# Look-ups of a deformable convolution as four 64x64 tiles of the array, into two PSUM banks

**Trace summary.** The page is one execution under the profiler, slowest core; times in us unless marked ns, Lnnn a source line. Parts: engine busy times, 40 slices in busy tenths (PEclk is TensorE's granted clock), DMA queues, the critical chain, the costliest instruction groups (busy, mean ns, idle before and its releaser), DMA issues.

```text
span 1585.7 us, 60317 instructions
## 1 busy us (share of the span) xinstructions
PE 1285.4 (81%) x26320; PEld 1163.7 (73%) x26320; DVE 1021.9 (64%) x2361; ACT 893.2 (56%) x1950; POOL 758.1 (48%) x728
## 2 busy tenths in 40 slices
PE   3673999999999899999999997595777777773593
PEld 1563899998999899988999997384665666663483
DVE  3851977869778779778598773165566656552164
ACT  1541667667666667665776762252677666451351
POOL 2376675757775767767767732202500020202155
PEclk9897899999999999999999998697789768675797
DMA  5788115121243222261211113611322221211400
GB/s 173 119 285 259 49 55 107 51 65 51 59 97 67 57 60 57 57 117 48 66 40 52 50 28 123 191 34 47 92 57 72 60 79 52 78 47 53 158 25 28
DMA packets 216203, 129.44 MB, mean 82 GB/s; under 512 B 129506, under 2 KB 197673, under 8 KB 214644
## 3 DMA queue, kind: packets, MB, share of 16 engines
q1 hardware_dynamic: 192644, 77.87, 19.2%
q0 software_dynamic: 23296, 47.71, 10.5%
HBM read 86.90 MB, written 48.21 MB: 85 GB/s over the span
## 4 chain that ended last, share of the span: by engine, by line
PE 65%; issue 11%; DVE 8%; SPq 7%; ACT 4%; DMA 2%; POOL 2%; POOLq 0%; DVEq 0%; ACTq 0%
PE S L1443 20%; PE LK L1454 19%; PE S L1573 4%; SPq L522 3%; PE PX L1424 2%; PE PX L1586 2%; PE S L1632 2%; POOL xbuf L626 2%; PE OF L1586 1%; PE OF L1416 1%; ACT arena L1354 1%; PE VX L1618 1%; PE RT L1664 1%; SPq L524 1%; SPq L462 1%
## 5 line engine op out<-in xcount | busy, mean ns | idle before, releaser
L639 POOL DMA_INDIRECT weights<-grid,rank x576 | 606.1, 1052 | 293.8 <-issue 171.9
L1443 PE MATMUL S<-arena 32*32 32x96 f32 x16512 | 390.5, 248 | 45.0 <-issue 25.7
L1443 PEld LDWEIGHTS S<-arena 32*32 32x32 f32 x16512 | 359.7, 108 | 68.1 <-issue 38.6
L1454 PE MATMUL LK<-arena 128*128 128x128 f32 x3072 | 352.2, 275 | 3.5 <-issue 1.9
L1454 PEld LDWEIGHTS LK<-arena 128*128 128x128 f32 x3072 | 348.0, 192 | 5.2 <-issue 2.1
L1210 ACT ACTIVATE arena<-S 128x480 f32<-128x480 f32 (+1 forms) x432 | 233.2, 563 | 113.0 <-PE S L1443 109.6
L626 POOL DMA_INDIRECT xbuf<-pay,slots x64 | 64.4, 1006 | 297.5 <-DVE rs_m L877 128.9
L1191 ACT ACTIVATE arena<-arena 128x1280 f32<-128x1280 f32 x96 | 129.0, 1343 | 43.7 <-DVE arena L828 43.7
L1199 ACT ACTIVATE arena<-arena,small 128x640 f32<-128x640 f32 x192 | 150.3, 853 | 0.0
L828 DVE TENSOR_TENSOR arena<-small,PX 128x1280 f32<-128x1280 f32 x96 | 147.6, 1579 | 0.0
L841 DVE TENSOR_TENSOR arena<-arena 128x640 f32<-128x640 f32 x96 | 83.7, 872 | 53.8 <-ACT arena L1195 51.9
(11 more groups left out here) (223 smaller groups left out, 1988.5 us busy)
## 6 DMA issues: line engine op xcount, KB each, us to landing
arena<-vpad SPq DMA_DIRECT2D x320, 40.0 KB
grid<-pay SPq DMA_DIRECT2D x4, 2592.0 KB
weights<-grid,rank POOLq DMA_INDIRECT x576
grid<-vdr SPq DMA_DIRECT2D x64, 128.0 KB, 3.7
xbuf<-first_row SPq DMA_DIRECT2D x1, 5330.0 KB, 58.8
arena<-xbuf SPq DMA_DIRECT2D x8, 650.0 KB, 8.8
vdr<-arena SPq DMA_DIRECT2D x32, 128.0 KB, 1.8
arena<-vdr SPq DMA_DIRECT2D x32, 128.0 KB
```

Of the source, the lines that this page charges most:

```text
L639: pool.indirect_dma_start(out=slabs[m % RING][:, k * PATCH:(k + 1) * PATCH], out_offset=None, in_=grid[0:(t // TB + 1) * GS * PATCHES, :], ...
L1443: ins = pe.matmul(S1[k % 3][i, (t - t0) * n:(t - t0 + 1) * n], left[h][i, t - a, :], right[h][i, t - a, :, :].rearrange("p s x -> p (s x)" ...
L1454: ins = pe.matmul(LK[:, (u % 4) * P:(u % 4 + 1) * P], vblk[s][:, x_, :], lane[:, x_, :], start=(x_ == 0), stop=(x_ == W - 1))
```

**Old kernel.**

- median of 3 runs: 1593.7 us
- profiled execution: 1587.51 us (span 1585.7 us)
- TensorE matmuls busy: 1285.4 us (81%)
- VectorE busy: 1021.9 us (64%)
- ScalarE busy: 893.2 us (56%)
- GpSimd busy: 758.1 us (48%)
- chain that ended last: PE 65%, of it L1443 20% and L1454 19%

**Computes.**

```python
v = (x @ v_w + v_b).reshape(b, h, w, G, C)              # G, C, K = 8, 32, 9
deform = (x @ qd_w + qd_b).reshape(b, h, w, G, K, 2)
scale = (x @ qs_w).reshape(b, h, w, G, K, 1) + dscale
deform = (deform + prior) * sigmoid(scale) * 6.0
weights = (x @ qw_w + qw_b).reshape(b, h, w, G, K)
samp = ...                       # 4 corners at (px, py), bilinear, zero outside
out = einsum('bhwgkc,bhwgk->bhwgc', samp, weights).reshape(b, h, w, G * C)
return out @ out_w + out_b
...
x = x + conv(layernorm(x)); x = x + moe(x); x = x + attention(x); x = x + moe(x)
```

**Patch.**

`look` uses two diagonal 64x64 blocks of `vblk` instead of the whole matrix, and puts even and odd x in different column halves of the array: the tile at row half r and column half c takes groups 2r and 2r+1 and x = c, c+2, ... Row half 0 accumulates in `LK`, row half 1 in `S1[2]`, which is also one of the three banks of `first`; even x is in PSUM partitions 0 to 63, odd x in 64 to 127. ScalarE copies two results of each unit, and the third chunk of the next `first` waits for the copy from `S1[2]`. `project` contracts over both halves with the rows of `out_w` laid out twice (`ow2`), which sums even and odd x: two matmuls in the place of one for each looked-up set. `ow2` is loaded by two more DMAs, `ow` by one smaller. The sampled tiles double in size and move to a free gap of the arena.

```diff
+HALF = P // 2
...
-        ow = sb("ow", [P, 2, D])
+        ow = sb("ow", [P, D])
+        ow2 = sb("ow2", [P, 2, 2, D])
...
-                (ow[:, :, :], out_w.rearrange("(n p) d -> p n d", p=P)),
+                (ow[:, :], out_w[P:2 * P, :]),
+                (ow2[0:HALF, :, :, :], out_w.rearrange("(s r i) d -> i s r d", s=2, i=HALF)),
+                (ow2[HALF:P, :, :, :], out_w.rearrange("(s r i) d -> i s r d", s=2, i=HALF)),
...
-                a.activation(samp0[:, j, :] if s == 0 else samp1[n % 2], LK[:, (u % 4) * P:(u % 4 + 1) * P], ACT.Copy)\
-                    .then_inc(*lk_s.step("lk"))
+                to = samp0[:, j, :, :] if s == 0 else samp1[n % 2]
+                a.activation(to[:, 1, :], S1[2][:, 0:P], ACT.Copy).then_inc(*lk_s.step("lk1"))
+                a.activation(to[:, 0, :], LK[:, 0:P], ACT.Copy).then_inc(*lk_s.step("lk"))
...
+                    if c == 2:
+                        pe.wait_ge(*lk_s.done("lk1", u - 1))
...
-                for x_ in range(W):
-                    ins = pe.matmul(LK[:, (u % 4) * P:(u % 4 + 1) * P], vblk[s][:, x_, :], lane[:, x_, :],
-                                    start=(x_ == 0), stop=(x_ == W - 1))
+                for x_ in range(0, W, 2):
+                    for c in range(2):
+                        for r, to in enumerate((LK, S1[2])):
+                            i = slice(r * HALF, (r + 1) * HALF)
+                            ins = pe.matmul(to[c * HALF:(c + 1) * HALF, 0:P], vblk[s][i, x_ + c, i], lane[i, x_ + c, :],
+                                            start=(x_ == 0), stop=(x_ == W - 2), tile_position=(r * HALF, c * HALF))
...
-                    second = sampg
+                    second = ((sampg, ow[:, :]),)
...
-                    second = samp1[LATE.index(t) % 2]
+                    second = tuple((samp1[LATE.index(t) % 2][:, r, :], ow2[:, 1, r, :]) for r in range(2))
...
-                pe.matmul(RT[:, 0:D], samp0[:, t % TB, :], ow[:, 0, :], start=False, stop=False)
-                pe.matmul(RT[:, 0:D], second, ow[:, 1, :], start=False, stop=True).then_inc(*pj_t.step("proj"))
+                for r in range(2):
+                    pe.matmul(RT[:, 0:D], samp0[:, t % TB, r, :], ow2[:, 0, r, :], start=False, stop=False)
+                for sampled, by in second:
+                    ins = pe.matmul(RT[:, 0:D], sampled, by, start=False, stop=(by is second[-1][1]))
+                ins.then_inc(*pj_t.step("proj"))
```

More of the change, by code:

```diff
@@ L221, in build @@
         first_row = sb("first_row", [P, ROW1])
-        arena_n = 33100
+        arena_n = 32200
         arena = sb("arena", [P, arena_n])
@@ L237, in build @@
         left = [part(HMAX * H).rearrange("p (t y) -> p t y", y=H) for _ in range(2)]
-        at[0] += 2 * HMAX * (P - H)
+        gap = at[0] + 2 * HMAX * (P - H)
+        samp0 = part(TB * 2 * P).rearrange("p (j r q) -> p j r q", j=TB, r=2)
+        samp1 = [part(2 * P).rearrange("p (r q) -> p r q", r=2) for _ in range(2)]
+        assert at[0] <= gap
+        at[0] = gap
         right = [part(HMAX * SLOTS * W).rearrange("p (t s x) -> p t s x", s=SLOTS, x=W) for _ in range(2)]
@@ L243, in build @@
         where = part(TB * 3 * GK).rearrange("p (j a k) -> p j a k", j=TB, a=3)
-        samp0 = part(TB * P).rearrange("p (j q) -> p j q", j=TB)
-        samp1 = [part(P) for _ in range(2)]
         spot = [part(3 * P).rearrange("p (a g r) -> p a g r", a=3, g=GS) for _ in range(2)]
@@ L374, in build @@
         ev_s = Steps(sem("ev_s"), " ".join(f"c{c}" for c in range(len(CHUNKS))))
-        lk_t, lk_s = Steps(sem("lk_t"), "lk"), Steps(sem("lk_s"), "lk")
+        lk_t, lk_s = Steps(sem("lk_t"), "lk"), Steps(sem("lk_s"), "lk1 lk")
         pj_v, pj_t = Steps(sem("pj_v"), "add stats aggr"), Steps(sem("pj_t"), "proj")
```

**Predicted.** The prediction took TensorE to pace the look-up stage before the change and GpSimd's gathers after it, once the slab ring drained. Sum: 1594 - 70 = about 1524 us, range 1505 to 1562 us.

**Effect.** Change in run time: -4.1%.

The kernel after took 1527.57 us (median of 4 runs, 1521.28 to 1530.52) against 1592.47 us before: a ratio of 0.9586, 95% interval 0.954 to 0.9631, or 65 us less. The spans of the profiled executions fell from 1585.7 to 1519.5 us.

The account below looks back on a forecast made before the run.

Parts of the forecast that it names:

- The step on the tiles: Look-up on TensorE: if four 64x64 tiles overlap, a record costs 28 to 40 ns, saving 105 to 175 us in all.
- The rival in which tiles that share rows or columns run one after another: Look-up on TensorE: 6144 records at 115 ns cost 350 us more, about 1940 us; slower by over 1%: chance 0.06.
- The step that only part of the 165 us reaches the end: Look-up stage: of 105 to 175 us less look-up, the stage was to end 60 to 80 us earlier.
- That nothing changes behind the stage: After the look-up stage: no change in time was expected.
- The step on what takes the rest: Look-up stage: GpSimd's gathers hold units to about 17 us once the slab ring drains, ending no earlier than about 860 us.
- new waits of VectorE for the gathers and of TensorE for VectorE: Look-up stage: two kinds of wait expected to appear as the units follow GpSimd's pace; no size given.
- VectorE busy 647 of 857 us: Look-up stage: VectorE's busy time, read beside its taking every gathered group in program order, at GpSimd's pace.
- the 70 of the sum: Whole kernel: 70 us taken from 1594 us, for a stage ending 60 to 80 us earlier.
- the second copy and the wait on the third chunk: Look-up stage, ScalarE: one added copy per unit, about 0.3 us, with slack; the forecast names no wait on the chunk.
- the doubled projection: Projection on TensorE: 48 added matmuls, some 10 us of TensorE.

**Why the prediction was right in its time and wrong in its mechanism.**

**The main cause of the gain: TensorE's shorter look-up.** The look-up stage was bound by TensorE, busy for 96% of its middle part, and the look-ups now cost it 187.4 us instead of 352.2. That this alone is the gain was shown by leaving out half of the columns x in the kernel before, with no other part of the change: 1517.6 us against 1593.0, ratio 0.9519, where the change gave 0.9586.

**The step on the tiles was right.** It put a record of a 64x64 tile at 28 to 40 ns, if the four tiles overlap as the 32x32 tiles of the expansion do; it took 30.5 ns, with records of 278 ns. The rival in which tiles that share rows or columns run one after another (115 ns a record, 350 us more) is refuted by that. The Trainium skill, "TensorEngine Tiling (Array Packing)", section Key Properties, says that different tiles can load weights and multiply in parallel; the trace agrees, by these 30.5 ns. The Trainium skill, on the same page, section Theoretical Speedup, gives its speedups by how small a dimension of the matrix is. Here the matrix was large but block-diagonal, and twice as many records of a quarter of the array each gave 352.2 / 187.4 = 1.88 times.

**The step that only part of the 165 us reaches the end was right, and its size came out** (60 to 80 us forecast for the stage, 68 us by the end of the last look-up, 65 us in the medians). That nothing changes behind the stage was right as well: 613.8 us from the last look-up to the end before, 615.4 after.

**The step on what takes the rest failed.** The prediction held that GpSimd's gathers, 1.35 us each, would set the units' pace once the ring of slabs had drained, with new waits of VectorE for the gathers and of TensorE for VectorE. The second kind of wait came (two places, 24 us each), the first did not: VectorE waited 1.7 us for gathers in all, since the slabs gathered ahead lasted to the end of the stage. With 5 instead of 9 gathers for each group, which frees GpSimd of about 350 us, the kernel took 1516.6 us, 0.45% less than the change by the ratios, within the intervals.

**In its place stands VectorE.** Its share in the chain that ended last rose from 8% to 21%. It is 86% busy between 165 and 845 us, and it works through a list in program order: the differences and weights of the next unit, the gathered groups (3.2 us each), the projected tiles, the addresses, and at times the routing. Shortening the product and the first addition of the gathered groups frees 68 us of VectorE: the kernel took 1492.6 us, ratio 0.9396 against 0.9586 for the change, 30 us less. On top of the fewer gathers the same edit gave 29 us (0.9541 to 0.936), so it is not the gathers that became cheaper. Taking another 91 us from TensorE's look-up, half of the columns x of the kernel after, gave 5 us (ratio 0.9556), within the intervals. So of these three only VectorE's list, when shortened, moved the time clearly. The row that the prediction itself read, VectorE busy 647 of 857 us, was taken as room; but a good part of the idle time is waits inside the list (84 us for the projection on TensorE before, 58 us after), and a shorter TensorE does not remove them all.

**Why the number held all the same: in part by luck.** The prediction let the gathers end 70 us earlier, by removing all of GpSimd's waits for VectorE, and the stage with them. The gathers ended 36 us earlier: 27 us of those waits stayed, and the gathers took 6.5 us more. The other 32 us came from the slabs gathered ahead: the last look-up had ended 42 us behind the start of the last gather and now ends 10 us behind it. The two add up to 68 us, near the 70 of the sum, for a reason that the sum doesn't have. But GpSimd was close: between 420 and 860 us it waited under 2 us for other engines, and it was done with the last group only about 2 us before VectorE took it. With half of the look-up left out VectorE did begin to wait for gathers near the end of the stage, 7.3 us in the kernel after and 15.7 us in the kernel before. In the latter kernel, 0.7% below the change, the gathers are 12% of the span in the chain that ended last. So GpSimd's pace is the next limit, about 10 us behind the change, and an estimate from it came out at nearly the same time. With VectorE's work shortened the gathers were cheaper (994 ns) and that limit lay lower: that kernel took 30 us less than the change without a wait for gathers.

**The additions:** the second copy and the wait on the third chunk were forecast to cost nothing, the doubled projection some 10 us of TensorE. The projection took 13 us more of TensorE (28.0 to 40.7). Against the kernel before with half of its look-up left out, all additions together cost about 10 us of the whole, with intervals that allow none and up to about 23, and that kernel was itself held by the gathers at its end; so it is not shown that they are off the path. The waits of ScalarE for VectorE's differences, 68 us in all and 8.2 us the longest, look like the new bottleneck in the list of waits; with the copies put ahead of the operation that waits they shrank to 12 us, and the kernel took 1521.1 us, ratio 0.955, within the intervals.

**What stays open:** why 68 us less on VectorE give 29 to 30 us and not all of it. The rest may go to its waits for TensorE and ScalarE; no run separates them. ScalarE, 75% busy in the stretch, had its order changed but never its work cut, so its share in the pace is untested. Why `first` takes 16 us more after the change is open too: the granted clock was lower (0.95 against 0.99), and no run sets it apart.

**What to carry to other kernels.**

When the bounding engine is relieved, ask of every other engine that works in program order how long its list is with its own waits in it, not only its busy share; the engine that comes next is seen by shortening its work, as here, and not by the largest wait in the table, which can be a symptom. A producer with a ring of buffers between it and its consumer limits nothing until the ring is empty: look at how far ahead it is at the end of the stage, and at whether the consumer ever waits for it. A block-diagonal matmul can be cut into the tiles of the array that hold the blocks, with the free column half used for another slice of the sum, if the sum of both halves can be folded into a later contraction; here that made the look-up 1.88 times as fast.

**What the runs showed of the hardware.**

A gather on GpSimd takes longer beside some operations of VectorE and not beside others. In the kernel after, the 58 gathers that started during the product of a gathered group (1152 elements in each partition, both inputs in SBUF) took 1.52 us on average and up to 2.14; the 119 that started during the differences (1280 or 1472 elements, one input in PSUM) took 0.95 us and none over 0.96, as long as those beside an idle VectorE. With the product and the first addition cut by 68 us the mean of the same 576 gathers fell from 1064 to 994 ns, 40 us in all, at a shortest time of 941 and 940 ns. The Trainium skill, "GPSIMD Engine Reference", section Specifications, says that GpSimd's interface to SBUF is shared with VectorE, with contention for instructions with two SBUF inputs, of which the product is one; the trace agrees, by 1.52 against 0.95 us.

Four tiles in a two-by-two of 64x64, which share rows and columns in pairs, overlap with two banks as outputs: records of about 0.27 us follow one another every 30.5 ns on average, where those of the whole array came every 352.2 us / 3072 = 115 ns.
